# Out projection by three fp32r products of high and low parts, in a fused attention and feed-forward kernel

**Trace summary.** The page is one execution under the profiler, slowest core; times in us unless marked ns, Lnnn a source line. Parts: engine busy times, 40 slices in busy tenths (PEclk is TensorE's granted clock), DMA queues, the critical chain, the costliest instruction groups (busy, mean ns, idle before and its releaser), DMA issues.

```text
span 123.6 us, 2236 instructions; the slowest of 8 cores (121.9 to 123.6 us)
## 1 busy us (share of the span) xinstructions
PE 116.8 (95%) x752; PEld 99.7 (81%) x752; DVE 103.5 (84%) x237; ACT 64.9 (52%) x192; POOL 65.3 (53%) x71
## 2 busy tenths in 40 slices
PE   6899959997999999999999999999999999999990
PEld 6884428885688888889988999999999999988860
DVE  1799559899989676999898879999999999999032
ACT  4010359998587696878833547444444144451000
POOL 3304672888999926996791443333333846531000
PEclk9999999999999999999999999999999999999999
DMA  4899778459999299999960000455455400000004
GB/s 87 190 292 315 221 158 211 152 114 216 337 298 324 74 286 234 347 311 318 323 266 3 0 0 5 162 176 163 142 172 180 174 27 0 0 0 5 0 0 170
DMA packets 6295, 19.94 MB, mean 161 GB/s; under 512 B 747, under 2 KB 1515, under 8 KB 5867
## 3 DMA queue, kind: packets, MB, share of 16 engines
q1 hardware_dynamic: 4972, 15.79, 41.2%
q0 software_dynamic: 1024, 3.80, 11.5%
q10 hardware_dynamic: 288, 0.22, 0.6%
HBM read 19.28 MB, written 0.52 MB: 160 GB/s over the span
## 4 chain that ended last, share of the span: by engine, by line
PE 73%; DMA 10%; POOL 5%; DVE 3%; SPq 2%; ACT 2%; issue 1%; DVEq 0%; POOLq 0%
PE bank L994 48%; DMA wkv_raw<-wkv 10%; PE bank L1139 8%; PE bank L1121 5%; PE bank L1109 5%; PE bank L1011 3%; POOL rstd L367 2%; PE bank L1205 2%; POOL km L374 1%; SPq L293 1%; POOL rope_S L401 1%; DVE xgTL L738 1%; PE bank L1062 1%; ACT xgTH L505 1%; ACT sq L498 1%
## 5 line engine op out<-in xcount | busy, mean ns | idle before, releaser
L452 POOL TENSOR_TENSOR low<-full,high 128x512 fp32r<-128x512 f32 x16 | 21.3, 1335 | 27.6 <-ACT high L583 27.6
L583 ACT ACTIVATE high<-full 128x512 fp32r<-128x512 f32 x32 | 19.5, 631 | 22.4 <-DVE full L927 22.4
L932 DVE TENSOR_TENSOR low<-full,high 128x512 fp32r<-128x512 f32 x16 | 23.9, 1494 | 0.0
L994 PE MATMUL bank<-x1H,high 128*128 128x256 f32 x64 | 18.4, 287 | 0.0
L994 PE MATMUL bank<-x1H,low 128*128 128x256 f32 x64 | 18.0, 281 | 0.0
L994 PE MATMUL bank<-x1L,high 128*128 128x256 f32 x64 | 17.9, 280 | 0.0
L927 DVE SCALAR_TENSOR_TENSOR full<-int,s_up 128x512 f32<-128x512 int32 x16 | 15.8, 986 | 0.0
L994 PEld LDWEIGHTS bank<-x1H,high 128*128 128x128 f32 x64 | 12.1, 189 | 1.0 <-POOL low L452 0.5
L994 PE MATMUL bank<-high,x2H 128*128 128x512 f32 x32 | 12.6, 395 | 0.0
L994 PE MATMUL bank<-high,x2L 128*128 128x512 f32 x32 | 12.6, 394 | 0.0
L994 PE MATMUL bank<-low,x2H 128*128 128x512 f32 x32 | 12.6, 393 | 0.0
(11 more groups left out here) (175 smaller groups left out, 278.5 us busy)
## 6 DMA issues: line engine op xcount, KB each, us to landing
int<-w_steps SPq DMA_DIRECT2D x16, 512.0 KB, 10.6
wkv_raw<-wkv SPq DMA_DIRECT2D x2, 512.0 KB, 11.4
s_up<-s_up_in SPq DMA_DIRECT2D x1, 1024.0 KB, 9.6
upB<-up_b POOLq DMA_DIRECT2D x1, 1024.0 KB, 7.8
wo_raw<-wo SPq DMA_DIRECT2D x1, 1024.0 KB, 8.4
dnA<-dn_a POOLq DMA_DIRECT2D x1, 768.0 KB, 10.3
xT_raw<-xT SPq DMA_DIRECT2D x2, 256.0 KB, 5.1
wq_raw<-wq SPq DMA_DIRECT2D x2, 256.0 KB, 7.1
```

Source lines behind the costliest of these rows:

```text
L452: nc.gpsimd.tensor_tensor(low_w, full_w, high_w.bitcast(F32), ALU.subtract).then_inc(low_up, 1)
L583: nc.scalar.activation(half_of(slots[j % SLOTS][HIGH], half), half_of(slots[j % SLOTS][FULL], half), ACT.Copy).then_inc(high, 1)
L932: nc.vector.tensor_tensor(low_w, full_w, high_w.bitcast(F32), ALU.subtract).then_inc(low_dn, 1)
L994: mm = nc.tensor.matmul(dst, w, m, start=(first and i == 0), stop=(last and i == len(pairs) - 1))
```

**Starting point.**

| What | Value |
| --- | --- |
| Timed runs | 126.37 us median of 3 (125.49 to 139.31) |
| Profiled execution | 125.43 us, span 123.6 us on the slowest core |
| Cores | spans of 121.9 to 123.6 us, granted clock 0.997 to 1.000 |
| TensorE | busy 116.8 us (95%) |
| VectorE | busy 103.5 us (84%) |
| ScalarE, GpSimd | busy 64.9 us (52%), 65.3 us (53%) |
| Chain that ended last | TensorE 73%, DMA 10%, GpSimd 5%, VectorE 3% |
| Transfer of `wo` | 1024 KB issued at 47.5 us, landed 8.4 us later |
| DMA engines, 44 to 64 us | 95% to 107% by the windows, 266 to 355 GB/s |
| Busy of 4.00 us, 48 to 52 us | TensorE 4.00, VectorE 4.00, ScalarE 3.11, GpSimd 3.21 |
| Busy of 4.00 us, 60 to 64 us | TensorE 4.00, VectorE 3.86, ScalarE 2.14, GpSimd 3.46 |

**Reference program.**

```python
q, k, v = projections of x;  q, k = rope(rms(q)), rope(rms(k))
scores = q @ k.T * SCALE, masked to a window of 256 positions
o = softmax(scores) @ v_all                      # 8 heads of 64, 256 rows a core
x1 = jnp.einsum('bto,do->btd', o, Wo)            # the out projection, 512 x 512
w_up = ((w_up_q - 7.5) * repeat(scale, 64)).T    # 4-bit weights
x2 = relu(x1 @ w_up + b_up + x1 @ w_up_lora_a @ w_up_lora_b)
w_down = ((w_down_q - 7.5) * repeat(scale, 64)).T
return x + x2 @ w_down + b_down + x2 @ w_down_lora_a @ w_down_lora_b
```

**Change tried.** The product of `wo` and `oS` is taken from three fp32r products of high and low parts. `wo_high` comes by a second transfer of `wo`, which casts, issued by GpSimd; `wo_low` is left by GpSimd in place of `wo_raw`; `oS` becomes a high part (ScalarE's copy, as before) and a low part that VectorE computes in rounds 10, 14, 18 and 20. The two first LoRA low parts move behind GpSimd's first weight steps.

```diff
+TURNED_ROUNDS = [10, 14, 18, 20]
...
-        oS = sm_("oS", [P, KD, T])
+        oS = [sm_(f"oS{p}", [P, KD, T], F32R) for p in "HL"]
...
-        wo_raw = sm_("wo_raw", [P, KD, D])
+        e = ExitStack()
+        wo_raw = sb("wo_raw", [P, KD, D], F32, e)
+        e.close()
+        wo_low = sm_("wo_low", [P, KD, D], F32R)
+        wo_high = sm_("wo_high", [P, KD, D], F32R)
...
+            pool.wait_ge(kn_ready, KT)
+            pool.wait_ge(values_ready, TT)
+            pool.wait_ge(qT_ready, TT)
+            pool.wait_ge(q_rstd, TT)
+            nc.gpsimd.dma_start(wo_high[:], wo).then_inc(wo_high_in, 16)
...
+            pool.wait_ge(lora_l, UP_B)
+            for c in range(KD):
+                pool.wait_ge(wo_in, 16)
+                pool.wait_ge(wo_high_in, 16)
+                nc.gpsimd.tensor_tensor(wo_low[:, c, :], wo_raw[:, c, :], wo_high[:, c, :].bitcast(F32), ALU.subtract).then_inc(wo_low_ready, 1)
...
-            for j in range(PREP - 2):
+            weight_low(0)
+            pool.wait_ge(ffn_dma, 16)
+            pool.wait_ge(upA_high, 16)
+            first_stack_low(upA, C_UPA, KD)
+            pool.wait_ge(low_up, 1)
+            weight_low(1)
+            pool.wait_ge(dnA_high, 16)
+            pool.wait_ge(lora_l, UP_B + 1)
+            first_stack_low(dnA, C_DNA, HT)
+            for j in range(2, PREP - 2):
                 weight_low(j)
...
+            def turned_low(i):
+                t, half = i // 2, i % 2
+                at = slice(t * P, t * P + P)
+                dve.wait_ge(o_out, i + 1)
+                nc.vector.tensor_tensor(oS[1][:, 2 * half:2 * half + 2, at], turned_out(i).rearrange("p (c q) -> p c q", c=2),
+                                        oS[0][:, 2 * half:2 * half + 2, at].bitcast(F32), ALU.subtract).then_inc(o_low, 1)
...
                     dequantise(k // 2, k % 2)
+                if i in TURNED_ROUNDS:
+                    turned_low(TURNED_ROUNDS.index(i))
                 if i in LOW_ROUNDS:
                     weight_low(LOW_ROUNDS.index(i))
...
                 if n % HH == 0 and i >= 2:
-                    pe.wait_ge(o_out, i - 1)
+                    pe.wait_ge(o_low, i - 1)
...
             def project_out(half, i):
-                pairs = [(wo_raw[:, c, i * P:i * P + P], oS[:, c, :]) for c in (2 * half, 2 * half + 1)]
-                mm = products(op_bank[i][:, 0:T], pairs, half == 0, half == 1)
+                chunks = (2 * half, 2 * half + 1)
+                w_high, w_low = [[w[:, c, i * P:i * P + P] for c in chunks] for w in (wo_high, wo_low)]
+                o_high, o_rest = [[o[:, c, :] for c in chunks] for o in oS]
+                if half == 0 and i == 0:
+                    pe.wait_ge(wo_high_in, 16)
+                products(op_bank[i][:, 0:T], zip(w_high, o_high), half == 0, False)
+                if i == 0:
+                    pe.wait_ge(wo_low_ready, 2 * half + 2)
+                products(op_bank[i][:, 0:T], zip(w_low, o_high), False, False)
+                if i == 0:
+                    pe.wait_ge(o_low, HALVES - 1 + half)
+                mm = products(op_bank[i][:, 0:T], list(zip(w_high, o_rest)), False, half == 1)
...
-            pe.wait_ge(wo_in, 16)
             pe.wait_ge(o_out, HALVES - 1)
```

More of the change, by code:

```diff
@@ L228, in build @@
             sem(n) for n in ("sc_ready", "sc_free", "scales_turned", "exp_ready", "pT_ready", "pt_act", "pt_dve", "pv_ready")]
-        rden_ready, on_ready, oT_ready, o_out = [sem(n) for n in ("rden_ready", "on_ready", "oT_ready", "o_out")]
+        rden_ready, on_ready, oT_ready, o_out, o_low = [sem(n) for n in ("rden_ready", "on_ready", "oT_ready", "o_out", "o_low")]
+        wo_high_in, wo_low_ready = sem("wo_high_in"), sem("wo_low_ready")
         op_ready, x1h, x1l = [sem(n) for n in ("op_ready", "x1h", "x1l")]
@@ L436, in _, with first_stack_low @@
                                         ALU.subtract).then_inc(lora_l, 1)
[L437 to L443, removed]
+            pool.wait_ge(lora_l, UP_B)
[3 more added lines that the diff above has]
+                nc.gpsimd.tensor_tensor(wo_low[:, c, :], wo_raw[:, c, :], wo_high[:, c, :].bitcast(F32), ALU.subtract).then_inc(wo_low_ready, 1)
+            def first_stack_low(w, col, n):
                 src = ffn[:, col:col + n * LR].rearrange("p (j r) -> p j r", r=LR).unsqueeze(2).to_broadcast([P, n, COPIES, LR])
@@ L577, in o_copy @@
                 act.wait_ge(oT_ready, i + 1)
-                nc.scalar.activation(oS[:, 2 * half:2 * half + 2, t * P:t * P + P], turned_out(i).rearrange("p (c q) -> p c q", c=2),
+                nc.scalar.activation(oS[0][:, 2 * half:2 * half + 2, t * P:t * P + P], turned_out(i).rearrange("p (c q) -> p c q", c=2),
                                      ACT.Copy).then_inc(o_out, 1)
@@ L992, in products @@
             def products(dst, pairs, first=True, last=True):
+                pairs = list(pairs)
                 for i, (w, m) in enumerate(pairs):
```

**Effect.** Change in run time: +4.1%.

The changed kernel takes 131.11 us (median of 4, from 130.74), the kernel before 126.11 us: a ratio of 1.0414, 95% interval 1.0353 to 1.0476. By the medians it is slower by 5.0 us. In some executions of every kernel one die is a few per cent slower, whatever the kernel; the ratios leave those out, and so do I where I compare single executions (131.10 and 131.11 us stay for the changed kernel; 125.49, 125.84 and 126.37 us for the one before). In the profiled executions the slowest core's span went from 123.6 to 129.0 us. TensorE was busy for 119.1 us (92% of the span) against 116.8 us (95%).

What follows compares the result with a forecast made beforehand. TensorE was taken to bound the projection by little, with VectorE nearly as full; despite TensorE's 1.3 us gain, VectorE's and GpSimd's delays start the feed-forward part 1.3 us later: 126.0 us becomes 127.3 us, range 125.0 to 129.3 us.

Steps and rivals of the forecast that it cites:

- they are ready near 63.5 us, just in time: Before the projection: GpSimd's four new low parts of `wo`, about 1.5 us each, 6 us, ready near 63.5 us.
- busy past 70 us: GpSimd's new parts keep it busy past 70 us, slowing VectorE's dequantisation (1.75 us against 0.68 us); an estimated 0.5 us added.
- from there TensorE sets the pace: From the feed-forward part's start, 1.3 us later than 67.9 us, TensorE sets the pace and the loss stays.
- TensorE's gain: In the projection: 32 fp32 records (7.1 us) replaced by 48 fp32r products (5.8 us), giving back 1.3 us.
- VectorE's four subtractions: Around the projection, in a stretch without gaps: 0.45 us each, 1.8 us in all, moving first x1L from 66.49 to 68.3 us.
- my place for the start, 69.2 us: Start of the feed-forward part: first x1L ends near 69.2 us, so that part begins 1.3 us later than 67.9 us.

**Why the prediction was wrong.**

I forecast 127.3 us (125.0 to 129.3), slightly slower; measured were 131.11 us. The direction was right, the size and the main cause were not.

**The main cause.** GpSimd's added work came late. Its four low parts of `wo` could only begin when the second, casting transfer had landed, at 61.4 us, and everything that GpSimd prepares for the feed-forward part stands behind them. TensorE waited for them, and VectorE's work in the first feed-forward steps fell beside a busy GpSimd. With those four subtractions and their waits left out the kernel took 126.74 us instead of 131.11 us (ratios of 1.0079 and 1.0414 to the kernel before), so they carry about 4.4 of the 5.0 us. It is their lateness and their place, not their amount: the same number of subtractions added to the kernel before, where they start at 56.35 us behind the low parts of the two LoRA tables, left it at 125.94 us (ratio 1.0035). And with no work left out, the transfer freed of the loads of step weights beside it and the low parts of the LoRA tables put back into GpSimd's idle time gave 127.16 us (ratio 1.0105).

**The step that failed: "they are ready near 63.5 us, just in time".** This was the step on GpSimd's four low parts of `wo`. At about 6 us for the four, it puts the start of the first near 57.5 us. The first transfer of `wo` had needed 8.4 us in the kernel before, and I let the second land about as fast, in a stretch where the DMA engines were already full. It took 13.1 us, and the low parts ran from 61.61 to 67.47 us. TensorE needed the first two before its third product and waited 2.54 us. With the loads of step weights held back until it had landed, the transfer took 10.5 us, so they cost it 2.6 us (over the eight cores it took 11.8 to 13.4 us with them and 10.0 to 11.8 us without), and the kernel fell to 129.55 us. The Trainium skill, page "DMA: Bandwidth & Descriptors", section "Queues, rings and completion order", says that a DMA engine serves the queue rows that have work in turn, packet by packet; by that rule a transfer on GpSimd's queue shares with the step loads on SyncE's whatever the order of issue. The 13.1 us with those loads and the 10.5 us without them agree with it, though no run tells this rule from another way of sharing.

**A second miss in the same step: I looked at GpSimd's busy stretch only for what it does to VectorE.** I wrote that it would be busy past 70 us and priced that at 0.5 us. It was busy until 79.7 us, and I did not follow its queue to the low part of the fourth feed-forward step's weights, which was done near 78.1 us where TensorE had begun that step at 73.82 us. With the loads of step weights held back the feed-forward part began at 68.02 us, as before, and the kernel was still 3.2% slower: TensorE waited 1.7 us for GpSimd's low parts and 0.4 us for VectorE. That the change also moved the low parts of two LoRA tables out of GpSimd's idle time into this queue I did not price; putting them back (on top of the held loads) gave 2.4 us, from 129.55 to 127.16 us.

**A third miss: "from there TensorE sets the pace".** In both kernels with the loads held back, the chain that ended last left TensorE where the feed-forward part began and ran on VectorE until the steps were nearly over, on all eight cores. Three of VectorE's operations near 76 us took 3.6 us of that chain beside GpSimd's late subtractions; with the LoRA parts put back GpSimd was free by then, they took 1.8 us, and the span was 1.4 us shorter. In the changed kernel itself the chain was TensorE's until 106.8 us on the slowest core, and VectorE's on four others.

**The clock: a cost that I had not foreseen, and that hardly moved the end.** Behind the wait the granted clock was 0.50 until about 68.3 us, 1.4 us lost in the projection. With idle products in the wait it stayed at 1.00, and the two fastest of four executions took 130.32 and 130.76 us, where the changed kernel took 131.10 and 131.11 us. That is 0.3 to 0.8 us less (the median of all four was 131.67 us): TensorE then waited for GpSimd's low parts of the steps.

**TensorE's gain: right in sign, somewhat too large.** I expected 1.3 us from 48 products at 0.12 us in place of 32 records at 0.22 us. In the kernel without GpSimd's low parts of `wo`, where nothing held it up, the projection took 6.1 us instead of 7.0 us, so 0.9 us.

**VectorE's four subtractions: a real mechanism, but a small share.** I had them bound the start of the feed-forward part near 69.2 us. In the changed kernel VectorE idled 2.56 us in this stretch, and leaving its four subtractions out gave 0.7 us by the medians (130.41 us), and 0.4 to 1.2 us by single executions (129.92 to 130.74 us). With GpSimd's low parts of `wo` gone instead, TensorE waited 1.39 us for x1L and began at 69.15 us, and the kernel took 126.74 us. So my place for the start, 69.2 us, came true only in a kernel that I had not forecast, one without GpSimd's parts. The slower VectorE beside a busy GpSimd is there too: the same dequantisation took 1.77 us there and 0.68 us alone, while x1L, which reads PSUM, stayed at 0.42 us. The Trainium skill, page "SBUF — State Buffer", section "SBUF: two separate sides", says that a VectorE operation with two SBUF inputs and a GpSimd operation that reads SBUF exclude each other for a whole instruction; these 1.77 us and 0.68 us agree.

**What stays open.** Of the span's 5.4 us, 4.1 us are there when the feed-forward part begins. The other 1.3 us arise later: TensorE waits once more, 0.8 us near 113 us, for a step's low part behind a dequantisation that took 1.78 us beside GpSimd's addition of the bias. The kernel before had the same long dequantisations and no such wait. That its steps' preparation was further ahead would explain it, but no run isolates it. For the last 1% of the 127.16 us kernel the chain names VectorE, but no run takes VectorE's added work out of that kernel. Nor were the LoRA parts put back alone, with the loads not held.

**What to carry to other kernels.**

When work is given to an engine that has idle time, don't compare amounts: follow its queue from the moment its last input lands to every later result that someone waits for. Here 4.9 us of such work cost 0.4 us when begun at 56 us, and 5.9 us of it cost 4.4 us with its waits when begun at 61.6 us. Ask also which neighbour is slowed while it works. A landing time read from the trace holds for the traffic of that trace: here a second transfer of the same size, in a stretch where the DMA engines were full, took 13.1 us where the first had taken 8.4 us. And when an engine's wait is removed, look for the next queue that arrives at the same time before booking the gain: the chain that ended last names it, where the longest wait does not.

**What the runs showed of the hardware.**

- In the changed kernel TensorE's granted clock fell from 1.00 to 0.50 for about 3.4 us on the slowest core, right behind a wait of 2.5 us; with work in that wait it stayed at 1.00. It fell to 0.50 on seven of the eight cores, on two of them (5 and 7) with a wait of only 1.3 and 1.2 us.
- On the eighth core of the same execution (core 6), whose wait for the low part was also 2.5 us, the clock was 1.00 in every window from 58 to 72 us. The same wait can be followed by the fall or not, and no run shows what decides it.
- The second, casting transfer of 1 MB took 13.1 us on the slowest core beside the loads of step weights (11.8 to 13.4 us over the cores) and 10.5 us without them (10.0 to 11.8 us). The first transfer, issued 0.5 us ahead of it on the other queue, took 12.0 us on that core and 7.0 to 12.0 us over the cores; in the kernel before it had taken 8.4 us on the slowest core and 7.1 to 10.1 us over the cores. So on some cores the second transfer delayed the first too, and on others it did not.
- A dequantisation of 128x512 on VectorE took 0.68 us beside an idle GpSimd and up to 2.35 us beside a busy one; a subtraction of 128x256 that reads PSUM took 0.42 us in both cases.
